# Four products of each chunk of a state-space scan move from VectorE to GpSimd, with a copy by ScalarE

## The chip, the cores and the metric

The kernel runs on one core of one Trainium2 chip. The metric is the device time of one execution in microseconds (us). A core has engines with a queue of instructions each, which run beside each other and wait for each other by semaphores: TensorE (PE in the profile; its weight loads are PEld), VectorE (DVE), ScalarE (ACT), GpSimd (POOL) and SyncE (SP), which here issues the transfers. SBUF is the memory on the chip, PSUM the banks into which TensorE writes its results.

## The reference

Four layers on an input of 2 x 1024 x 256: a Mamba layer, a bidirectional state-space layer and two attention layers. The change lies in the first two, in the scan that both have. For each of 512 channels and 16 states n it carries a state h through time:

```python
def step(h, inp):
    dt_t, B_t, C_t, u_t = inp
    dA = jnp.exp(dt_t[:, :, None] * A)
    h = h * dA + (dt_t * u_t)[:, :, None] * B_t[:, None, :]
    y = jnp.einsum('bdn,bn->bd', h, C_t)
    return (h, y)
```

dt, B, C and u come out of matrix products ahead of the scan (the chunk's "head": norms, projections, a convolution or its like, the step dt). The second layer does it once forward and once backward in time.

## The kernel before

**Tiling.** Channels lie on the partitions, in four blocks of 128, and time along the row. A chunk is 512 time steps of all channels (TC). There are 12: 0 to 3 are the first layer (two of each of the two batch entries), then for each entry two forward and two backward of the second layer: 4, 5 forward, 6, 7 backward, 8, 9 forward, 10, 11 backward. An odd chunk ("second") begins with the states that the one before it left in hlast. In a chunk there are 32 half-units h (HALVES): one state n of one pair of channel blocks, pair 0 for h of 0 to 15, pair 1 for h of 16 to 31. All 384 are numbered through as `at`.

**One half-unit** takes these steps; the names are functions, the lines those of the profile:

- TensorE, `spread` (L1556): one matmul that puts row n of B, the same on all partitions, into PSUM bank 2 + at % 2. It waits until that bank's last reader, the product of at - 2, is done.
- VectorE, `load` (L2121), called the product here: hbuf[at % 5] = (dt*u) times B out of that bank, 128x1024. It waits for dt*u (w_ready), the broadcast (bcast) and, since hbuf has 5 slots (RING), for the sums of at - 5 (summed).
- ScalarE, `decays` (L1928): exp(dt*A) into PSUM, two of 128x512.
- VectorE, `scan` (L2136): two scans of 128x512, in place in hbuf.
- ScalarE, `save` (L1936): in the even chunks, the last column of the states into hlast.
- GpSimd, the weighing (L1324): hbuf times row n of C, which SP has loaded into one of three slots of cbuf. It waits for that load (ld_c) and for the scans (scanned), in even chunks for `save` (saved).
- TensorE, `add_state` (L1576): adds the weighed states into PSUM banks 0 and 1, with matmuls by the identity. At h of 0 and 16 a product with D stands ahead of them (L1569), which waits until the banks are read out (y_free).

The sums of a pair are read out at h = 17 and at h = 1 of the next chunk: by VectorE's `gate` (L2144) for the first layer and the backward chunks, by ScalarE's `keep_sums` (L1941) for the forward ones.

**The order** is written out by hand, slot by slot, each engine its own:

```python
# TensorE
spread(at + 2); add_state(at - 2); side.up_to(h)
# VectorE
load(at + 1); scan(at); [gate]; side.up_to(h)
# ScalarE
decays(at, 0); save(at - 1); decays(at, 1); [keep_sums]; side.up_to(h)
# GpSimd
weigh(at); side.up_to(h)
```

`side` is the work on the next chunk's head: generators whose `yield` tells the slot at which a piece is issued. On GpSimd these are the convolution's sums (L1187 to L1193), the norm (L1203, L1205, slots 7 and 8), the addition of the skip (`skip`, L1211, L1213, L1215, slots 15, 18 and 21, for a batch entry's second layer), the split of B into three parts of 16 bits (`split_b`, L1221 at slot 23, L1229 at 24) and the step's dt and dt*u (`step_of` L1236, `input_of` L1242). Behind the split B's parts are stored and read back by SP's queue, on which the loads of C stand too. Because B is cut into three parts, one matmul with 48 rows adds them up again in PSUM.

Of the kernel before, what the change touches and what calls it, by code (L numbers as in the profile page):

```python
# [13 lines left out]
P = 128  # L14
# [4 lines left out]
NS = 16  # L19
# [6 lines left out]
KE = DI // P  # L26
# [125 lines left out]

class Beside:
# [22 lines left out]
def build(nc, x, cond_t, cols_in, rows_in, ada_w, ada_b, w0, w1, wdt, w23, mask2_row, mask2_col, mask3_row, mask3_col,  # L176
          out):
    ctx = ExitStack()
    with ctx:
# [17 lines left out]
        cbuf = sb("cbuf", [P, CRING, TC])  # L197
        hlast = sb("hlast", [P, KE, NS])
# [151 lines left out]
        bcast, dbu, decay = sem("bcast"), sem("dbu"), sem("decay")  # L350
# [808 lines left out]
        def _(pool):  # L1159
# [16 lines left out]
            def convolve(k):  # L1176

                c, w = WORK[k], ws[k % 2]
                yield 0
                if k >= 2:  # L1180
                    pool.wait_ge(dbu, HALVES * (k - 1))
                elif k == 1:
                    pool.wait_ge(ada_ready, 2)
                pool.wait_ge(taken_act, taken(G["xi", k, EP]))
                taps, ws_last = xi[:, EP, :], w[:, EP, :]
                at = C_CONVW + EP * CONV
                link(pool.tensor_scalar(ws_last, taps[:, 3:3 + TC], cols[:, at + 3:at + 4],  # L1187
                                        cols[:, C_CONVB + EP:C_CONVB + EP + 1], ALU.mult, ALU.add))
# [61 lines left out]

            def beside(j):
# [80 lines left out]
        def _(pe):  # L1332
# [215 lines left out]
            def spread(at):  # L1548
# [3 lines left out]
                if at >= 2:  # L1552
                    pe.wait_ge(dbu, at - 1)
# [55 lines left out]
        def _(act):  # L1609
# [67 lines left out]
            def step_in(k, e):  # L1677
# [6 lines left out]
                elif k >= 2:  # L1684
                    act.wait_ge(dbu, HALVES * (k - 1))
# [243 lines left out]

            def save(at):  # L1930
# [43 lines left out]
        def _(dve):  # L1974
# [149 lines left out]
            def scan(at):  # L2124
# [6 lines left out]
                dve.wait_ge(dbu, at + 1)  # L2131
# [145 lines left out]
```

## Time and profile before

| | |
|---|---|
| median of three runs | 2242.05 us |
| lowest and highest | 2237.53 and 2243.84 us |
| the profiled execution, its own time | 2237.73 us |
| its span, first to last instruction | 2235.9 us |
| of it the twelve chunks | 1475 us |
| mean granted clock of TensorE | 0.939 |
| busy share PE, DVE, ACT, POOL | 86, 83, 53, 51% |

The twelve chunks run from 89.1 us, when the first scan starts, to 1564.5. Ahead of them the first head is made, behind them follow the attention layers, in which GpSimd does next to nothing. A busy share is a mean over all of it and over engines that wait for each other in turn; which of them holds the others up has to be read place by place, from the chain that ended last and from what ended each wait. The timeline rows below give for an instruction (or several of one line in a row) its start in us from the beginning of the span, its duration in us, its engine and line, and in brackets the idle time of its engine just before it and what ended that.

### The profile page before, as it was taken

How to read it: one execution, taken by the hardware profiler on the slowest of the kernel's cores; microseconds unless marked ns; L12 is line 12 of the kernel's file. 1: busy time of each engine (PE TensorE's matmuls, PEld its weight loads, DVE VectorE, ACT ScalarE, POOL GpSimd, SP SyncE). 2: the span in 40 equal slices, each digit the busy share in tenths (PEclk: the TensorE clock that was granted, in tenths of full speed). 3: DMA queues.
4: the chain of work that ended last, by engine and by line, in shares of the span. 5: the costliest groups of instructions: out<-in, count | busy, mean ns of one | idle time of the engine just before them, and what ended most of it. 6: DMA issues, size and time to landing. Idle time of an engine off the chain costs nothing.

```text
span 2235.9 us, 19266 instructions
## 1 busy us (share of the span) xinstructions
PE 1934.1 (86%) x6016; PEld 773.0 (35%) x6016; DVE 1862.0 (83%) x2189; ACT 1194.1 (53%) x2143; POOL 1150.4 (51%) x584
## 2 busy tenths in 40 slices
PE   6688998989898889888888888899799779999986
PEld 2223433324343333333333333243563323333323
DVE  2667989899999999999999999998667488888813
ACT  2536455455556555544655555554451356666672
POOL 2466868778878777678788777776000000000000
PEclk9699999989999999989999999999996789999998
DMA  5141212122222222222222222322031053330001
GB/s 188 40 135 63 70 63 72 57 72 66 76 67 72 75 72 75 73 61 71 72 71 73 76 71 76 96 73 79 11 92 24 11 107 42 42 36 2 2 1 38
DMA packets 80714, 143.20 MB, mean 64 GB/s; under 512 B 14587, under 2 KB 19643, under 8 KB 80076
## 3 DMA queue, kind: packets, MB, share of 16 engines
q1 hardware_dynamic: 80612, 141.98, 22.7%
q8 instruction: 47, 0.77, 0.1%
q14 instruction: 55, 0.45, 0.1%
HBM read 132.34 MB, written 9.01 MB: 63 GB/s over the span
## 4 chain that ended last, share of the span: by engine, by line
PE 54%; DVE 23%; POOL 8%; ACT 6%; issue 6%; DMA 2%; SPq 1%; POOLq 0%; DVEq 0%; ACTq 0%
PE psum L1576 17%; DVE hbuf L2136 10%; PE psum L680 6%; POOL hbuf L1324 5%; PE psum L1411 5%; PE psum L666 4%; DVE hbuf L2121 4%; DVE gain L956 4%; PE psum L646 4%; PE psum L561 3%; PE psum L1556 2%; PE psum L1569 2%; PE psum L1438 2%; PE psum L1387 2%; PE psum L550 2%
## 5 line engine op out<-in xcount | busy, mean ns | idle before, releaser
L1324 POOL TENSOR_TENSOR hbuf<-hbuf,cbuf 128x1024 f32<-128x1024 f32 x384 | 902.3, 2357 | 364.2 <-DVE hbuf L2136 179.7
L1576 PE MATMUL psum<-hbuf,ident 128*128 128x512 f32 x1536 | 791.2, 639 | 147.3 <-POOL hbuf L1324 147.1
L1928 ACT ACTIVATE psum<-slots,cols 128x512 f32<-128x512 f32 x768 | 524.2, 687 | 411.8 <-DVE hbuf L2136 409.1
L2121 DVE TENSOR_TENSOR hbuf<-slots,psum 128x1024 f32<-128x1024 f32 x384 | 460.0, 1198 | 50.9 <-PE psum L1556 48.7
L2136 DVE TENSOR_TENSOR_SCAN hbuf<-psum,hlast,hbuf 128x512 f32<-128x512 f32 x384 | 470.1, 1265 | 21.8 <-ACT psum L1928 21.8
L2136 DVE TENSOR_TENSOR_SCAN hbuf<-psum,hbuf 128x512 f32<-128x512 f32 x384 | 447.1, 1204 | 12.1 <-ACT psum L1928 11.8
L1576 PEld LDWEIGHTS psum<-hbuf,ident 128*128 128x128 f32 x1536 | 273.4, 196 | 464.3 <-issue 276.6
L956 DVE TENSOR_REDUCE gain<-psum 128x1 f32<-128x512 f32 x512 | 314.4, 680 | 74.4 <-PE psum L646 74.2
L646 PE MATMUL psum<-slots 99*128 99x512 bf16 x512 | 212.6, 419 | 25.2 <-DVE gain L968 13.1
L511 POOL COPY wl<-hbuf 128x512 f32<-128x512 f32 x8 | 4.9, 616 | 443.0 <-PE psum L680 414.4
L666 PE MATMUL psum<-slots 102*128 102x512 bf16 x512 | 194.8, 388 | 6.4 <-ACT xn_flat L837 1.7
L837 ACT ACTIVATE slots<-psum 128x512 f32<-128x512 f32 x256 | 133.8, 623 | 69.4 <-PE psum L666 69.4
L1556 PE MATMUL psum<-bcs,pick 48*128 48x512 bf16 x384 | 150.9, 394 | 13.0 <-DVE hbuf L2121 10.7
L1556 PEld LDWEIGHTS psum<-bcs,pick 48*128 48x128 bf16 x384 | 35.7, 93 | 267.1 <-issue 167.4
L837 ACT ACTIVATE xn_flat<-psum 128x512 f32<-128x512 f32 x128 | 70.4, 606 | 80.4 <-PE psum L666 80.4
L666 PEld LDWEIGHTS psum<-slots 102*128 102x128 bf16 x512 | 49.5, 98 | 140.4 <-issue 49.2
L1411 PE MATMUL psum<-slots,wl 128*128 128x512 f32 x192 | 88.9, 592 | 0.0
L646 PEld LDWEIGHTS psum<-slots 99*128 99x128 bf16 x512 | 51.1, 100 | 100.8 <-DVE gain L956 68.7
L680 PE MATMUL psum<-slots,wl 128*32 128x512 f32 x512 | 66.9, 643 | 7.5 <-issue 7.5
L837 ACT ACTIVATE wl<-psum 128x512 f32<-128x512 f32 x128 | 70.8, 621 | 3.7 <-PE psum L666 3.7
L1936 ACT ACTIVATE hlast<-hbuf 128x2 f32<-128x2 f32 x192 | 39.2, 204 | 52.8 <-DVE hbuf L2136 52.5
L1387 PE MATMUL psum<-w_gated,slots 128*128 128x256 f32 x256 | 61.7, 387 | 6.1 <-DVE slots L2144 6.1
(261 smaller groups left out, 1949.7 us busy)
## 6 DMA issues: line engine op xcount, KB each, us to landing
cbuf<-scr_c SPq DMA_DIRECT2D x384, 256.0 KB, 3.1
slots<-scr_qk SPq DMA_DIRECT2D x96, 128.0 KB
scr_qk<-slots SPq DMA_DIRECT2D x10, 512.0 KB, 2.8
wl<-in_w SPq DMA_DIRECT2D x1, 3968.0 KB, 12.3
wl<-in_ada_w SPq DMA_DIRECT2D x1, 3584.0 KB
xt<-in_x SPq DMA_DIRECT2D x2, 1024.0 KB, 12.4
wl<-in_w SPq DMA_DIRECT2D x2, 1024.0 KB, 6.1
out<-xt SPq DMA_DIRECT2D x2, 1024.0 KB, 4.8
```

The costliest lines, as they stand in the source:

```text
L646: pe.matmul(psum[:, 4 + n % 4, :], st[0:K_MAX, 0, h, i * P:(i + 1) * P], st[0:K_MAX, 1, h, side * 512:side * 512 + 512], start=True, stop= ...
L666: pe.matmul(psum[:, 1 + n % 3, :], st[0:K_EXP, 1, h, i * P:(i + 1) * P], st[0:K_EXP, 0, h, a * 512:a * 512 + 512], start=True, stop=True). ...
L680: last = pe.matmul(psum[h * 32:h * 32 + 32, 0, :], v_quad[job % 2][:, ip * 2 + il, h, :], probs[g % 2][h][:, il * 512:il * 512 + 512], sta ...
L837: act.activation(probs[g % 2][h][:, il * 512:il * 512 + 512], psum[:, 1 + n % 3, :], ACT.Exp).then_inc(exped, 1)
L956: dve.tensor_reduce(half_max[:, n % 2, at:at + 1], psum[:, 4 + n % 4, :], AX.X, ALU.max).then_inc(maxed, 1)
L1324: pool.tensor_tensor(hs, hs, cbuf[:, at % CRING:at % CRING + 1, :].to_broadcast([P, 2, TC]), ALU.mult).then_inc(weighed, 1)
L1411: last = pe.matmul(ps, w[:, m, at:at + P], src[:, m, :], start=m == 0, stop=m == KD - 1)
L1556: pe.matmul(psum[:, 2 + at % 2, :], pick[:, n:n + 1].to_broadcast([3 * NS, P]), bcs[0:3 * NS, k % 2 * TC:(k % 2 + 1) * TC], start=True, st ...
L1576: last = pe.matmul(psum[:, q, :], ident[:, :], hbuf[:, at % RING, q, :], start=False, stop=n == NS - 1, skip_group_check=True)
L1928: act.activation(decay_bank(at, q), dts[k % 2][:, e, :], ACT.Exp, scale=coefficient(WORK[k], e, n)).then_inc(decay, 1)
L2121: dve.tensor_tensor(hbuf[:, at % RING, :, :], ws[k % 2][:, 2 * p:2 * p + 2, :], psum[:, 2 + at % 2:3 + at % 2, :].to_broadcast([P, 2, TC]) ...
L2136: dve.tensor_tensor_scan(hs, decay_bank(at, q)[:, way], hs, hlast[:, e, n:n + 1] if c.second else 0.0, ALU.mult, ALU.add).then_inc(scanned, 1)
```

## The change

GpSimd makes the products of half-units 3, 18, 21 and 24 of each chunk, 48 of the 384. As it doesn't read B out of the PSUM bank, ScalarE first copies the bank into a new buffer in SBUF, `bbuf`, of one slot. The copy stands behind the second decay of the slot, two half-units ahead of the one that needs it; GpSimd's product stands at the head of the same slot, ahead of that slot's weighing. VectorE's products of these half-units fall away, and its scans of them wait for a new semaphore, `dbu_pool`. The broadcast that follows into the same bank waits for the copy (`b_copied`) in place of the product. Other waits that counted products count those that VectorE still makes.

```diff
+def by_pool(at):
+    return at % HALVES in (3, 18, 21, 24)
+def loaded_by(at, pool):
+    return sum(by_pool(n) == pool for n in range(at + 1))
...
+        bbuf = sb("bbuf", [P, TC])
...
+            def load(at):
+                k, h = divmod(at, HALVES)
+                p = h // NS
+                pool.wait_ge(w_ready, k * KE + 2 * p + 2)
+                pool.wait_ge(b_copied, loaded_by(at, True))
+                if at >= RING:
+                    pool.wait_ge(summed, at - RING + 1)
+                pool.tensor_tensor(hbuf[:, at % RING, :, :], ws[k % 2][:, 2 * p:2 * p + 2, :],
+                                   bbuf[:, :].rearrange("p (o t) -> p o t", o=1).to_broadcast([P, 2, TC]), ALU.mult).then_inc(dbu_pool, 1)
...
                 for h in range(HALVES):
                     at = j * HALVES + h
+                    if by_pool(at + 2):
+                        load(at + 2)
                     pool.wait_ge(ld_c[at % CRING], 16 * (at // CRING + 1))
...
-                if at >= 2:
-                    pe.wait_ge(dbu, at - 1)
+                if at >= 2 and by_pool(at - 2):
+                    pe.wait_ge(b_copied, loaded_by(at - 2, True))
+                elif at >= 2:
+                    pe.wait_ge(dbu, loaded_by(at - 2, False))
...
+            def copy_b(at):
+                act.wait_ge(bcast, at + 1)
+                n = loaded_by(at, True)
+                if n > 1:
+                    act.wait_ge(dbu_pool, n - 1)
+                act.activation(bbuf[:, :], psum[:, 2 + at % 2, :], ACT.Identity).then_inc(b_copied, 1)
...
                     if at not in AHEAD:
                         decays(at, 1)
+                    if by_pool(at + 2):
+                        copy_b(at + 2)
...
-                dve.wait_ge(dbu, at + 1)
+                if by_pool(at):
+                    dve.wait_ge(dbu_pool, loaded_by(at, True))
+                else:
+                    dve.wait_ge(dbu, loaded_by(at, False))
...
-                    if at + 1 < TOTAL:
+                    if at + 1 < TOTAL and not by_pool(at + 1):
                         load(at + 1)
```

On GpSimd, chunk 4 from slot 17 to slot 23 (L1324, after it L1347, is the weighing; L1213 and L1215, after it L1223 and L1225, the skip; L1221, after it L1231, the split of B). Before:

```order
L1324 TENSOR_TENSOR hbuf<-hbuf,cbuf 128x1024 [waits saved,ld_c2]
L1213 TENSOR_TENSOR xn_flat<-xn_flat,wl 128x1024
L1324 TENSOR_TENSOR hbuf<-hbuf,cbuf 128x1024 [waits saved,ld_c0,pool_step]
L1324 TENSOR_TENSOR hbuf<-hbuf,cbuf 128x1024 [waits saved,ld_c1]
L1324 TENSOR_TENSOR hbuf<-hbuf,cbuf 128x1024 [waits saved,ld_c2]
L1215 TENSOR_TENSOR xt<-xt,xn_flat 128x1024
L1324 TENSOR_TENSOR hbuf<-hbuf,cbuf 128x1024 [waits saved,ld_c0]
L1324 TENSOR_TENSOR hbuf<-hbuf,cbuf 128x1024 [waits saved,ld_c1]
L1221 TENSOR_TENSOR wl<-wl,wdts 16x512 [waits taken_act,b_hi,weighed]
```

and after, with the new product as L1269:

```order
L1347 TENSOR_TENSOR hbuf<-hbuf,cbuf 128x1024 [waits saved,ld_c2]
L1223 TENSOR_TENSOR xn_flat<-xn_flat,wl 128x1024
L1269 TENSOR_TENSOR hbuf<-slots,bbuf 128x1024 [waits b_copied,summed,w_ready,pool_step]
L1347 TENSOR_TENSOR hbuf<-hbuf,cbuf 128x1024 [waits saved,ld_c0]
L1347 TENSOR_TENSOR hbuf<-hbuf,cbuf 128x1024 [waits saved,ld_c1]
L1347 TENSOR_TENSOR hbuf<-hbuf,cbuf 128x1024 [waits saved,ld_c2]
L1225 TENSOR_TENSOR xt<-xt,xn_flat 128x1024
L1269 TENSOR_TENSOR hbuf<-slots,bbuf 128x1024 [waits summed,b_copied,w_ready]
L1347 TENSOR_TENSOR hbuf<-hbuf,cbuf 128x1024 [waits saved,ld_c0]
L1347 TENSOR_TENSOR hbuf<-hbuf,cbuf 128x1024 [waits saved,ld_c1]
L1231 TENSOR_TENSOR wl<-wl,wdts 16x512 [waits taken_act,b_hi,weighed]
```

Two products have come in between the skip and the split, each ahead of the weighing of a half-unit two or three before its own; the order of the rest is as it was.

On VectorE, chunk 4, products 23 and 24 with the scans around them (L2121, after it L2156, is the product; L2136, after it L2174, the scan, which is named SCALAR_TENSOR_TENSOR here). Before:

```order
L2121 TENSOR_TENSOR hbuf<-slots,psum 128x1024 [waits summed,bcast]
L2136 SCALAR_TENSOR_TENSOR hbuf<-psum,hbuf 128x512 [waits decay,dbu]
L2136 SCALAR_TENSOR_TENSOR hbuf<-psum,hbuf 128x512 [waits decay]
L2121 TENSOR_TENSOR hbuf<-slots,psum 128x1024 [waits summed,bcast]
L2136 SCALAR_TENSOR_TENSOR hbuf<-psum,hbuf 128x512 [waits decay,dbu]
L2136 SCALAR_TENSOR_TENSOR hbuf<-psum,hbuf 128x512 [waits decay]
```

and after:

```order
L2156 TENSOR_TENSOR hbuf<-slots,psum 128x1024 [waits summed,bcast]
L2174 SCALAR_TENSOR_TENSOR hbuf<-psum,hbuf 128x512 [waits decay,dbu]
L2174 SCALAR_TENSOR_TENSOR hbuf<-psum,hbuf 128x512 [waits decay]
L2174 SCALAR_TENSOR_TENSOR hbuf<-psum,hbuf 128x512 [waits decay,dbu]
L2174 SCALAR_TENSOR_TENSOR hbuf<-psum,hbuf 128x512 [waits decay]
```

The scans of 22 and 23 now follow each other with no product between them.

## Rows read from the trace of the kernel before

**Rows 1.** page: busy time by engine (share of span); chain that ended last.
```profile
PE 1934.1 (86%) x6016; PEld 773.0 (35%) x6016; DVE 1862.0 (83%) x2189; ACT 1194.1 (53%) x2143; POOL 1150.4 (51%) x584
...
PE 54%; DVE 23%; POOL 8%; ACT 6%; issue 6%; DMA 2%; SPq 1%; POOLq 0%; DVEq 0%; ACTq 0%
```

**Rows 2.** page, costliest groups: operation and its count; busy, mean ns; idle before.
```profile
L1324 POOL TENSOR_TENSOR hbuf<-hbuf,cbuf 128x1024 f32<-128x1024 f32 x384 | 902.3, 2357 | 364.2 <-DVE hbuf L2136 179.7
...
L2121 DVE TENSOR_TENSOR hbuf<-slots,psum 128x1024 f32<-128x1024 f32 x384 | 460.0, 1198 | 50.9 <-PE psum L1556 48.7
...
L837 ACT ACTIVATE xn_flat<-psum 128x512 f32<-128x512 f32 x128 | 70.4, 606 | 80.4 <-PE psum L666 80.4
```

**Rows 3.** windows, the twelve chunks, sums of us and busy us.
```profile
sum 1475.40, PE 1310.54 PEld 510.62 DVE 1377.34 ACT 808.52 POOL 1116.10; mean PE 109.21 PEld 42.55 DVE 114.78 ACT 67.38 POOL 93.01
```

**Rows 4.** windows, thirteen TensorE stretches: us; busy PE, PEld, DVE, ACT, POOL; PEclk.
```profile
619.48:699.38 79.90, 79.90 (x225) 36.87 (x225) 77.58 (x78) 44.84 (x95) 66.64 (x31) 0.98 0.23 69
...
sum 532.90, PE 532.43 PEld 230.16 DVE 498.57 ACT 263.60 POOL 389.79; mean PE 40.96 PEld 17.70 DVE 38.35 ACT 20.28 POOL 29.98
```

**Rows 5.** timeline of VectorE, chunk 5, scan of half-unit 2.
```profile
738.65 2.46 DVE L2136 TENSOR_TENSOR_SCAN hbuf<-psum,hlast,hbuf 128x512 f32<-128x512 f32 x2 [2.44 <-ACT psum L1928]
```

**Rows 6.** timeline of VectorE, chunk 4, products 23 and 24.
```profile
691.79 1.22 DVE L2121 TENSOR_TENSOR hbuf<-slots,psum 128x1024 f32<-128x1024 f32 x1 [1.07 <-PE psum L1556]
...
695.75 1.22 DVE L2121 TENSOR_TENSOR hbuf<-slots,psum 128x1024 f32<-128x1024 f32 x1 [0.48 <-PE psum L1556]
```

**Rows 7.** timeline of VectorE, free-running products of chunks 1, 8 and 11.
```profile
325.50 1.20 DVE L2121 TENSOR_TENSOR hbuf<-slots,psum 128x1024 f32<-128x1024 f32 x1
...
326.61 2.45 DVE L2136 TENSOR_TENSOR_SCAN hbuf<-psum,hlast,hbuf 128x512 f32<-128x512 f32 x2
...
1098.59 1.21 DVE L2121 TENSOR_TENSOR hbuf<-slots,psum 128x1024 f32<-128x1024 f32 x1
...
1450.81 1.21 DVE L2121 TENSOR_TENSOR hbuf<-slots,psum 128x1024 f32<-128x1024 f32 x1
```

**Rows 8.** timeline of VectorE, chunk 3, the gate of the first half.
```profile
557.51 1.19 DVE L2144 TENSOR_TENSOR slots<-psum,slots 128x1024 f32<-128x1024 f32 x1
```

**Rows 9.** timeline of TensorE, chunk 4, two broadcasts and the sums between.
```profile
699.27 0.39 PE L1556 MATMUL psum<-bcs,pick 48*128 48x512 bf16 x1
...
699.59 1.98 PE L1576 MATMUL psum<-hbuf,ident 128*128 128x512 f32 x4
...
701.50 0.39 PE L1556 MATMUL psum<-bcs,pick 48*128 48x512 bf16 x1
```

**Rows 10.** timeline of GpSimd, chunk 4, waits, the split, weighing 27.
```profile
680.96 2.36 POOL L1324 TENSOR_TENSOR hbuf<-hbuf,cbuf 128x1024 f32<-128x1024 f32 x1 [0.54 <-ACT hlast L1936]
...
693.01 2.35 POOL L1324 TENSOR_TENSOR hbuf<-hbuf,cbuf 128x1024 f32<-128x1024 f32 x1 [2.63 <-ACT hlast L1936]
...
701.43 2.34 POOL L1324 TENSOR_TENSOR hbuf<-hbuf,cbuf 128x1024 f32<-128x1024 f32 x1 [1.46 <-ACT hlast L1936]
...
703.85 1.15 POOL L1221 TENSOR_TENSOR wl<-wl,wdts 16x512 f32<-16x512 f32 x1
...
714.06 2.36 POOL L1324 TENSOR_TENSOR hbuf<-hbuf,cbuf 128x1024 f32<-128x1024 f32 x1 [0.65 <-DMA cbuf<-scr_c]
```

**Rows 11.** timeline of GpSimd, chunk 8, the same waits.
```profile
1159.87 2.35 POOL L1324 TENSOR_TENSOR hbuf<-hbuf,cbuf 128x1024 f32<-128x1024 f32 x1 [0.66 <-ACT hlast L1936]
...
1171.04 2.35 POOL L1324 TENSOR_TENSOR hbuf<-hbuf,cbuf 128x1024 f32<-128x1024 f32 x1 [1.74 <-ACT hlast L1936]
...
1179.46 2.35 POOL L1324 TENSOR_TENSOR hbuf<-hbuf,cbuf 128x1024 f32<-128x1024 f32 x1 [1.46 <-ACT hlast L1936]
```

**Rows 12.** timeline of GpSimd, chunk 2, weighings from half-unit 20.
```profile
448.52 6.99 POOL L1324 TENSOR_TENSOR hbuf<-hbuf,cbuf 128x1024 f32<-128x1024 f32 x3 [1.50 <-ACT hlast L1936]
```

**Rows 13.** timeline of TensorE, chunk 4, sums of half-unit 28.
```profile
723.68 3.78 PE L1576 MATMUL psum<-hbuf,ident 128*128 128x512 f32 x4 [4.90 <-POOL hbuf L1324]
```

**Rows 14.** windows, TensorE alone, there: us, PE busy, PEclk, DMA, GB/s.
```profile
723.70:727.40 3.70, 3.70 (x5) 0.50 0.28 91
```

More of the change, by code:

```diff
@@ L349, in build @@
         diag_ready, conv_diag_ready, out_weights_ready = sem("diag_ready"), sem("conv_diag_ready"), sem("out_weights_ready")
-        bcast, dbu, decay = sem("bcast"), sem("dbu"), sem("decay")
+        bcast, dbu, dbu_pool, decay = sem("bcast"), sem("dbu"), sem("dbu_pool"), sem("decay")
+        b_copied = sem("b_copied")
         scanned, weighed, summed = sem("scanned"), sem("weighed"), sem("summed")
@@ L1180, in convolve @@
                 if k >= 2:
-                    pool.wait_ge(dbu, HALVES * (k - 1))
+                    pool.wait_ge(dbu, loaded_by(HALVES * (k - 1) - 1, False))
                 elif k == 1:
@@ L1684, in step_in @@
                 elif k >= 2:
-                    act.wait_ge(dbu, HALVES * (k - 1))
+                    act.wait_ge(dbu, loaded_by(HALVES * (k - 1) - 1, False))
                 ps, bias = take("dt", k, e), cols[:, column:column + 1]
@@ L1764, in head @@
                     if k >= 2:
-                        act.wait_ge(dbu, HALVES * (k - 1))
+                        act.wait_ge(dbu, loaded_by(HALVES * (k - 1) - 1, False))
                     elif k == 1:
```

## The prediction

> **What bounds the kernel now.** I read the page first: VectorE is busy for 83% of the span and TensorE's matmuls for 86%, and yet the chain that ended last runs through TensorE for 54% and through VectorE for only 23% [rows 1]. In the twelve chunks VectorE is busy for 1377 of 1475 us [rows 3], so it looks like the bound. The chain says otherwise, and I followed it chunk by chunk, since all that counts is whether a product that leaves VectorE lies on it.
>
> A chunk has 32 half-units; "scan u" and "product u" are those of half-unit u of a chunk. Where no other engine holds VectorE, a product starts and 1.11 us later its next scan (325.50 and 326.61 in [rows 7]); with the two scans that is some 3.4 us a half-unit. TensorE takes 2.23 us for a half-unit's broadcast and sums, 699.27 to 701.50 [rows 9], and more where matmuls of the next chunk's head stand beside them: there its broadcasts, and the products that wait for them, come 3.96 us apart, 691.79 and 695.75 [rows 6]. In such a stretch TensorE is late and VectorE waits. The table of stretches shows what to look for: in 619.48 to 699.38 the matmul time equals the stretch, and over the thirteen stretches that I cut out of the chain it is 532 of 533 us [rows 4]. They hold half-units 16 to 24 of nearly every chunk, and also 2 to 17 of chunk 2 and 2 to 23 of chunk 4.
>
> A second kind of place is the start of a chunk behind a forward one (5, 6, 9, 10): scan 2 waits 2.44 us for a decay [rows 5] that stands in ScalarE's queue behind the copy of the sums, and that copy waits for TensorE.
>
> **The change, part by part.** *Removed:* 48 products (4 in each of 12 chunks) from VectorE, each worth 1.11 us on its clock, 53.3 us in all; the mean row, 1.198 us, has the overlap with the scan in it [rows 2]. What of it lies on the chain:
> - Product 3 (it stands ahead of scan 2). In 5, 6, 9 and 10 the wait of rows 5 swallows it. In 0 to 4 and 7 TensorE's stretch begins at the gate just before it, or runs already. In 8 and 11 VectorE runs on without a wait until GpSimd, or TensorE, takes over [rows 7]: two gains of 1.1.
> - Product 18 (ahead of scan 17, which the gate of the first half follows). In 3 and 7 nothing holds VectorE, the gate starts without idle time [rows 8], and it moves up by 1.1; elsewhere the gate, or the copy of the sums, waits for TensorE.
> - Products 21 and 24 (ahead of scans 20 and 23): inside TensorE's stretches, except in chunk 1, where VectorE runs free from scan 22 on [rows 7]: one gain of 1.1 for 24.
>
> In 3 and 7 I keep 0.3 of the 1.1 (the ends are 0 and 1.1): the sums of 16, which the gate lets go, also need the weighing of 16, and that comes one product of GpSimd later, behind the skip's L1211 in the same slot. The gains are 1.1 + 1.1 + 1.1 + 0.3 + 0.3 = 3.9 us.
>
> *Added on ScalarE:* 48 copies of 128x512 out of PSUM, 0.61 us each by the row of that form [rows 2], 29 us. Over a ScalarE that is busy for 53% of the span [rows 1] their length costs nothing. Their place may: the copy waits for the broadcast of two half-units on, with the rest of the slot and the next decays queued behind it. Where TensorE is late, scan u-1 started one product (1.1 us) after that broadcast; now a copy and a decay come first, 0.6 + 0.7, some 0.2 us more. These are TensorE's stretches, where the broadcast after it binds anyhow, so I count 0; the other end is 48 x 0.2 = 10 us.
>
> *Added on GpSimd:* 48 products. No row shows this one, but the weighing has its form (128x1024, two operands in SBUF, one of them broadcast): 2.357 us [rows 2]. From below nothing speaks for less, from above the same row is the nearest; I take it. That is 113 us, 9.4 a chunk, over an engine that is busy for 51% of the span [rows 1]. What counts is the room between the new product and the next place where GpSimd is on the chain. That place, in the even chunks, is L1221, the split of B: ScalarE's part, L1229, the store of B's parts, and on SP's queue behind that the load of C for half-unit 27, for which the weighing of 27 waits 0.65 us (714.06 in [rows 10]); then four operations of the step, the weighing of 28, TensorE, and with it the start of the next chunk.
> - Chunk 4: from L1211 to L1221 GpSimd is idle for 0.54 + 2.63 + 1.46 = 4.63 us [rows 10]. The products 18, 21 and 24 all fall in: 3 x 2.36 = 7.07. L1221 comes 2.4 us late, and nothing behind it gives that back: +2.4.
> - Chunk 8, the same work: 0.66 + 1.74 + 1.46 = 3.86 us of room [rows 11]: +3.2.
> - Chunk 2: behind the convolution's operations GpSimd waits 1.50 us before the weighing of 20 [rows 12], which TensorE waits for. Product 21 goes in ahead of it: 2.36 - 1.50 = 0.9, with 0.3 from ScalarE's order: +1.2.
> - Chunks 0, 6 and 10: product 24 falls into a wait for TensorE: 0. The odd chunks don't have that chain: 0.
>
> *Waits:* scan u now waits for GpSimd's product. By the same counts it is done half a microsecond or more ahead of need, but for 21 in chunk 2 and 24 in 4 and 8, which the prices above hold. GpSimd's product waits for the ring slot of u-5, with the weighing of u-2 queued behind it and TensorE waiting for that; the sums of u-5 end before the copy does in all twelve chunks: 0.
>
> **Sum:** -3.9 + 6.8 = +2.9 us. The profiled execution took 2237.7 us around its span of 2235.9, at the low end of the runs; their median is 2242.05. 2237.7 + 2.9 = 2240.6; set on the median, with which the next runs will be compared, **2245 us**. A measurement of this kernel tells about 0.3% (6.7 us) from no change, so this is none.
>
> **The rivals.**
> *The relief goes through.* If VectorE's waits for TensorE were only the echo of a late VectorE, all 53 us come off: 2242 - 53 = 2189. For it: 1377 of 1475 us. Against it: the waits end at a TensorE whose matmuls fill the stretches [rows 4]. Half of it, 27 us and 2215, comes out if the long waits shrink and only the short ones stay. The Trainium skill (Perfetto Trace Analysis, Identifying the Most-Contended Engine) says to optimize first the engine of the highest occupancy, and not to judge TensorE by its matmul time; with weight loads busy for 35% of the span it would name VectorE here and make it 2189. The chain of this trace speaks against that rule. Chances: 0.05 for all, 0.13 for half.
>
> *GpSimd becomes the bound (slower).* One mechanism: its products pile up ahead of L1221, TensorE waits for the weighings of 22 and 23, and its clock falls. After a wait of 4.90 us for GpSimd four matmuls took 3.78 us [rows 13] at a granted clock of 0.50 [rows 14], the lower of its two levels (1.2 GHz), where 699.59 to 701.50 is 1.91 [rows 9]: 1.8 more. It decides where that wait grows to 2 or 3 us, about what I find in 4 and 8. Price: the sum's 2.9, 3 x 1.8 for the clock in 2, 4 and 8, 2 x 1.5 if 3 and 7 don't catch up either, and the 0.6 gained there: 12 us, 2254. Chance 0.26.
>
> **How the numbers follow.** Forecast 0.56, GpSimd the bound 0.26, half of the relief 0.13, all of it 0.05. So faster 0.18, within 0.3% 0.56, slower 0.26. The range leaves out the two cases of relief (0.18). Its low end has every bound on the good side, 1.1 in all five gains (5.5) and no loss, against the profiled execution: 2237.7 - 5.5 = 2232. Its high end reaches past 2254 for a part of the copies' 10: 2260. The forecast's own range is 2238 to 2252.
>
> **What would show it.** Right: VectorE's busy time falls by about 57 us, and its idle time ahead of products (for TensorE) and scans (for ScalarE) grows by nearly as much; the stretches of rows 4 keep their length; the split of B in chunks 4 and 8 comes 2 to 3 us later against the chunk's start, and these two chunks are longer by that; 1 and 11 are shorter by 1. Wrong: one of 5, 6, 9 and 10 is shorter by over 1 us, so that rows 5 was misread; the new product takes other than 2.3 to 2.4 us; the granted clock of chunk 4 or 8 falls by more than 0.02.

## The result, and the profile after

The changed kernel takes 2246.14 us (median of 20 runs, 2243.68 to 2252.67) against 2242.24 for the kernel before (20 runs): a ratio of 1.0022, 95% interval 1.0014 to 1.0031, or +4.9 us (3.1 to 7.0). (The ratio is not that of the medians: these differ by 3.9 us, the means by 5.0.) The forecast was 2245, no change that a measurement can tell, with a range of 2232 to 2260. So the number held, in part by luck. Most of its steps held too; two gains were mis-sized, in chunks 4 and 11, and cancelled each other, and half of the measured difference or more is in no term of the sum.

The page of the kernel after, busy time by engine and the chain that ended last (against [rows 1]):

```profile
PE 1940.1 (87%) x6016; PEld 774.6 (35%) x6016; DVE 1810.9 (81%) x2141; ACT 1213.3 (54%) x2191; POOL 1259.4 (56%) x632
...
PE 53%; DVE 22%; POOL 10%; issue 6%; ACT 6%; DMA 2%; SPq 1%; POOLq 0%; DVEq 0%; ACTq 0%
```

VectorE lost 51 us of work and the span grew by 6.5. On the chain VectorE's share fell by one point, TensorE's by one, and GpSimd's rose by two; a second profile of the unchanged kernel has 55, 21 and 9% there, so shifts of a point or two on the chain say nothing. The costliest groups say where VectorE's time went (line, engine, operation and count, then busy time, mean ns, and the idle time ahead with what ended it):

```profile
L1347 POOL TENSOR_TENSOR hbuf<-hbuf,cbuf 128x1024 f32<-128x1024 f32 x384 | 900.7, 2356 | 236.5 <-ACT hlast L1969 110.3
...
L2174 DVE TENSOR_TENSOR_SCAN hbuf<-psum,hlast,hbuf 128x512 f32<-128x512 f32 x384 | 470.3, 1267 | 43.7 <-ACT psum L1953 43.7
L2174 DVE TENSOR_TENSOR_SCAN hbuf<-psum,hbuf 128x512 f32<-128x512 f32 x384 | 447.4, 1207 | 60.5 <-ACT psum L1953 54.0
...
L2156 DVE TENSOR_TENSOR hbuf<-slots,psum 128x1024 f32<-128x1024 f32 x336 | 403.1, 1200 | 38.1 <-PE psum L1581 37.1
...
L1269 POOL TENSOR_TENSOR hbuf<-slots,bbuf 128x1024 f32<-128x1024 f32 x48 | 113.1, 2356 | 25.3 <-ACT bbuf L1961 23.4
...
L1961 ACT ACTIVATE bbuf<-psum 128x512 f32<-128x512 f32 x48 | 28.5, 594 | 87.5 <-PE psum L1581 87.5
```

The same groups of scans on the page of the kernel before:

```profile
L2136 DVE TENSOR_TENSOR_SCAN hbuf<-psum,hlast,hbuf 128x512 f32<-128x512 f32 x384 | 470.1, 1265 | 21.8 <-ACT psum L1928 21.8
L2136 DVE TENSOR_TENSOR_SCAN hbuf<-psum,hbuf 128x512 f32<-128x512 f32 x384 | 447.1, 1204 | 12.1 <-ACT psum L1928 11.8
```

VectorE now stands idle for 43.7 + 60.5 us ahead of the scans and for 38.1 ahead of the products; before it was 21.8 + 12.1 and 50.9, the last of these in [rows 2]. So VectorE waits 57.5 us more, where I had forecast nearly 57; its busy time fell by 51.1, where I had forecast 57. The wait has moved from the product to the scan: where the product is gone, the scan is the first to meet a late TensorE, by way of a decay that stands in ScalarE's queue behind the copy (L1961), and the copies waited 87.5 us for TensorE's broadcasts. GpSimd's product costs 2.356 us, as the weighing does. The scans, the products and the weighings have the mean times that they had before, to 3 ns, so none of these instructions got longer here by the two engines' working side by side. The sums over the twelve chunks, to be read against [rows 3]:

```profile
sum 1481.87, PE 1316.41 PEld 511.89 DVE 1325.78 ACT 827.73 POOL 1225.04; mean PE 109.70 PEld 42.66 DVE 110.48 ACT 68.98 POOL 102.09
```

So all of the 6.5 us lies in the chunks: 1475.4 became 1481.9.

### The profile page after: what moved, and what is told of

It is laid out like the page before. It is cut to its first block, busy times and chain, and to the rows that moved or that the text cites. A ratio compares the mean times of both kernels' runs of the same rounds, so it can differ in the third digit from the quotient of the medians.

```text
span 2242.4 us, 19371 instructions
## 1 busy us (share of the span) xinstructions
PE 1940.1 (87%) x6016; PEld 774.6 (35%) x6016; DVE 1810.9 (81%) x2141; ACT 1213.3 (54%) x2191; POOL 1259.4 (56%) x632
## 4 chain that ended last, share of the span: by engine, by line
PE 53%; DVE 22%; POOL 10%; issue 6%; ACT 6%; DMA 2%; SPq 1%; POOLq 0%; DVEq 0%; ACTq 0%
PE psum L1601 17%; DVE hbuf L2174 10%; POOL hbuf L1347 6%; PE psum L690 6%; PE psum L1434 4%; PE psum L676 4%; DVE gain L966 4%; PE psum L656 4%; DVE hbuf L2156 4%; PE psum L571 3%; PE psum L1581 2%; PE psum L1410 2%; PE psum L1461 2%; PE psum L1594 2%; PE psum L560 2%
## 5 line engine op out<-in xcount | busy, mean ns | idle before, releaser
L1347 POOL TENSOR_TENSOR hbuf<-hbuf,cbuf 128x1024 f32<-128x1024 f32 x384 | 900.7, 2356 | 236.5 <-ACT hlast L1969 110.3
L2174 DVE TENSOR_TENSOR_SCAN hbuf<-psum,hlast,hbuf 128x512 f32<-128x512 f32 x384 | 470.3, 1267 | 43.7 <-ACT psum L1953 43.7
L2174 DVE TENSOR_TENSOR_SCAN hbuf<-psum,hbuf 128x512 f32<-128x512 f32 x384 | 447.4, 1207 | 60.5 <-ACT psum L1953 54.0
L2156 DVE TENSOR_TENSOR hbuf<-slots,psum 128x1024 f32<-128x1024 f32 x336 | 403.1, 1200 | 38.1 <-PE psum L1581 37.1
L1581 PE MATMUL psum<-bcs,pick 48*128 48x512 bf16 x384 | 151.7, 396 | 12.3 <-DVE hbuf L2156 10.4
L1269 POOL TENSOR_TENSOR hbuf<-slots,bbuf 128x1024 f32<-128x1024 f32 x48 | 113.1, 2356 | 25.3 <-ACT bbuf L1961 23.4
L656 PEld LDWEIGHTS psum<-slots 99*128 99x128 bf16 x512 | 51.1, 100 | 100.9 <-DVE gain L966 68.8
L1961 ACT ACTIVATE bbuf<-psum 128x512 f32<-128x512 f32 x48 | 28.5, 594 | 87.5 <-PE psum L1581 87.5
```

Of the source, the lines that this page charges most:

```text
L656: pe.matmul(psum[:, 4 + n % 4, :], st[0:K_MAX, 0, h, i * P:(i + 1) * P], st[0:K_MAX, 1, h, side * 512:side * 512 + 512], start=True, stop= ...
L1347: pool.tensor_tensor(hs, hs, cbuf[:, at % CRING:at % CRING + 1, :].to_broadcast([P, 2, TC]), ALU.mult).then_inc(weighed, 1)
L1581: pe.matmul(psum[:, 2 + at % 2, :], pick[:, n:n + 1].to_broadcast([3 * NS, P]), bcs[0:3 * NS, k % 2 * TC:(k % 2 + 1) * TC], start=True, st ...
L2156: dve.tensor_tensor(hbuf[:, at % RING, :, :], ws[k % 2][:, 2 * p:2 * p + 2, :], psum[:, 2 + at % 2:3 + at % 2, :].to_broadcast([P, 2, TC]) ...
L2174: dve.tensor_tensor_scan(hs, decay_bank(at, q)[:, way], hs, hlast[:, e, n:n + 1] if c.second else 0.0, ALU.mult, ALU.add).then_inc(scanned, 1)
```

## The experiments

Twelve further runs stand beside the kernel before. Times are medians; the ratio is to the runs of before on the same chip, whose medians were 2241.50 us for the first row and for relief, copies and products, 2241.22 for the three half-unit rows and the short fillers, and 2240.11 for the other four. Three rows look different by the two measures: relief alone is 2.1 us above before by the medians and 0.2 below by the ratio, half-unit 3 alone and the nine other chunks are each 1.1 above by the medians and 3.8 and 3.6 by the ratio. The executions of each of these three spread over 9 to 11 us.

| kernel | us | ratio | 95% interval |
|---|---|---|---|
| the change again | 2246.31 | 1.0022 | 1.0012 to 1.0032 |
| the kernel before again | 2241.07 | 1.0007 | 0.9998 to 1.0016 |
| relief alone | 2243.55 | 0.9999 | 0.9987 to 1.0012 |
| copies alone | 2241.90 | 1.0007 | 0.9997 to 1.0018 |
| GpSimd's products alone | 2250.55 | 1.0040 | 1.0024 to 1.0055 |
| half-unit 3 alone | 2242.28 | 1.0017 | 1.0006 to 1.0029 |
| half-unit 18 alone | 2245.27 | 1.0017 | 1.0008 to 1.0026 |
| half-units 21 and 24 alone | 2244.74 | 1.0023 | 1.0014 to 1.0033 |
| chunks 2, 4 and 8 alone | 2246.50 | 1.0030 | 1.0018 to 1.0042 |
| all chunks but 2, 4 and 8 | 2241.16 | 1.0016 | 1.0005 to 1.0027 |
| short fillers on TensorE | 2241.86 | 0.9997 | 0.9987 to 1.0007 |
| long fillers on TensorE | 2242.73 | 1.0016 | 1.0005 to 1.0027 |

The same from one profile each: by how many us a chunk, from its first scan to that of the next (chunk 11: to its last scan), is longer than in the first profile of before. The fillers are left out.

| chunk | 0 | 1 | 2 | 3 | 4 | 5 | 6 | 7 | 8 | 9 | 10 | 11 |
|---|---|---|---|---|---|---|---|---|---|---|---|---|
| the change | 0.0 | -1.0 | 1.5 | -0.3 | 0.7 | -0.3 | 1.6 | 0.2 | 1.9 | -0.3 | 1.7 | 1.1 |
| the change again | 0.2 | -1.0 | 1.5 | -0.2 | 0.3 | -0.3 | 1.6 | 0.2 | 1.8 | -0.2 | 1.7 | 1.1 |
| before again | 1.4 | 0.0 | 0.0 | 0.0 | 0.0 | 0.0 | 0.0 | 0.0 | 0.2 | -0.1 | 1.9 | 1.1 |
| relief | -0.1 | -1.0 | 0.9 | -0.5 | -1.8 | -0.4 | 1.6 | -0.5 | -0.2 | -0.5 | 1.3 | 2.7 |
| copies | 0.2 | 0.0 | 0.1 | -0.1 | -1.0 | 0.4 | 0.4 | 0.0 | 0.0 | 0.0 | -0.1 | 0.4 |
| products | -0.1 | 0.0 | 1.9 | 1.7 | 0.9 | -0.4 | 1.3 | 1.6 | 2.5 | 0.4 | 0.4 | 1.4 |
| 3 | 1.2 | 0.0 | 0.2 | -0.1 | -2.1 | -0.5 | 1.2 | 0.3 | -1.3 | -0.4 | 1.3 | 2.7 |
| 18 | 0.2 | 0.0 | 0.2 | -0.3 | 0.9 | -0.4 | 1.7 | 0.1 | 1.6 | -0.2 | 1.8 | 1.1 |
| 21 and 24 | 0.2 | -1.0 | 2.9 | -0.3 | -0.3 | -0.4 | 1.3 | 0.4 | 1.3 | -0.2 | 1.8 | 1.1 |
| chunks 2, 4, 8 | 0.2 | 0.0 | 1.0 | -0.5 | 0.3 | -0.4 | 1.5 | 0.4 | 1.8 | -0.3 | 1.6 | 1.1 |
| all but 2, 4, 8 | -0.8 | -0.6 | 0.0 | -0.4 | -1.2 | 0.5 | 0.4 | 2.2 | 0.2 | 0.5 | 0.4 | -0.3 |

**Relief, copies and products apart.** Three kernels each take one part of the change. Main lines of each edit, against the changed kernel; the rest is left out (...):

```diff
 relief alone: products left out, no copy, no product on GpSimd
-                if by_pool(at):
-                    dve.wait_ge(dbu_pool, loaded_by(at, True))
+                if by_pool(at):
+                    if at >= RING:
+                        dve.wait_ge(summed, at - RING + 1)
...
 copies alone: VectorE keeps its products
+                if by_pool(at):
+                    dve.wait_ge(b_copied, loaded_by(at, True))
...
-                    if at + 1 < TOTAL and not by_pool(at + 1):
+                    if at + 1 < TOTAL:
...
 products alone: into a spare buffer, VectorE keeps its own
-                pool.tensor_tensor(hbuf[:, at % RING, :, :], ws[k % 2][:, 2 * p:2 * p + 2, :],
+                pool.tensor_tensor(spare[:, :, :], ws[k % 2][:, 2 * p:2 * p + 2, :],
...
```

> VectorE's products of half-units 3, 18, 21 and 24 are left out (all but the very first 3), and nobody makes them: no copy, no product on GpSimd; the scan of such a half-unit works on what the slot holds. It is the relief of VectorE alone. By my sum it is worth 3.9 us at most 5.5: chunks 1, 8 and 11 shorter by 1.1 each, 3 and 7 by up to 1.1, the others within 0.4; 2238. By the rival, that the waits of VectorE are only the echo of a late VectorE, it is worth half or all of 53 us: 2215 or 2189.

Measured 0.9999: no gain. VectorE's work in this kernel is as small as in the changed one, and it waits more (page of the relief alone, busy time, and two of the costliest groups):

```profile
PE 1940.7 (87%) x6016; PEld 775.7 (35%) x6016; DVE 1811.9 (81%) x2142; ACT 1192.5 (53%) x2143; POOL 1149.4 (51%) x584
...
L2169 DVE TENSOR_TENSOR_SCAN hbuf<-psum,hbuf 128x512 f32<-128x512 f32 x384 | 446.5, 1206 | 31.4 <-ACT psum L1949 31.4
L2150 DVE TENSOR_TENSOR hbuf<-slots,psum 128x1024 f32<-128x1024 f32 x337 | 404.7, 1201 | 69.7 <-PE psum L1577 68.1
```

With nothing added anywhere, 50 us less work on VectorE buy nothing: even the good end of the interval, 2.9 us, is a seventeenth of them. That ends the rival of the relief, half of it included. My own 3.9 lies just outside the interval too. By chunk the profile shows both halves of this nothing: chunks 6, 10 and 11 are longer by 5.6 us together, the other nine shorter by 4.1, of which 1.8 lie in chunk 4, where I had forecast none.

> ScalarE's 48 copies alone: VectorE still makes all products, out of PSUM, and waits for the copy where there is one; GpSimd has nothing new. By my sum 0, with 10 us as the other end: 2242 to 2244. If the copies with their wait for the broadcast are what costs chunks 6 and 10 (scan 17 waited 1.5 us for a decay there), these two are longer by 1 to 1.7 us, and the total by 4 to 10: 2246 to 2252.

Measured 1.0007, an interval that holds no change and ends at 4.0 us. Chunk 6 is longer by 0.4 and chunk 10 shorter by 0.1. A cost of the copies isn't seen, as I had it; one below 4 us isn't ruled out by the times alone.

> GpSimd's 48 products alone, at their places and with waits for the broadcast, w and the ring slot, but into a spare buffer (dt*u times dt*u of one block, result in bfloat16); VectorE still makes all products and its scans wait for the spare one too. By my sum the pile-up ahead of the split of B costs 1.2, 2.4 and 3.2 us in chunks 2, 4 and 8, 6.8 in all, with no gains against it: 2249. If GpSimd costs nothing and the loss of the changed kernel is ScalarE's or the clock's, it is within 2 us of before: 2240 to 2244.

Measured 1.0040, 9 us (5.4 to 12.3). The spare product took 2.13 us and not 2.36 (it writes bfloat16 and reads no bbuf), so this is if anything low. Chunks 2 and 8 lose 1.9 and 2.5, chunk 4 only 0.9. Chunks 3 and 7 lose 1.7 and 1.6, which I had only in the rival; but there it was to come behind product 18, and in the profile all of it has come by the scan of half-unit 1. Of the three parts, GpSimd's products are the only one that costs anything by itself.

**By chunk.**

```diff
 def by_pool(at):
-    return at % HALVES in (3, 18, 21, 24)
+    return at // HALVES in (2, 4, 8) and at % HALVES in (3, 18, 21, 24)
```

and the same with `not in (2, 4, 8)`.

> The four products go to GpSimd in chunks 2, 4 and 8 alone (12 products, 12 copies). By my prediction's steps all losses are here: +1.2, +2.4 and +3.2, less 1.1 for product 3 of chunk 8: +5.7, 2247. By the profiles so far (product and copy against the relief alone) 2 is longer by 1 to 2, 4 by 0 to 2, 8 by 1.5 to 2: +3 to 6, 2244 to 2247. If the pile-up ahead of the split of B doesn't matter and the loss is spread over all chunks, a quarter of 4.9: 2243.

> The four products go to GpSimd in the other nine chunks (36 products, 36 copies). By my prediction's steps only gains are here: 1.1 in 1 and 11, 0.3 in 3 and 7: -2.8, 2239. If the loss is spread over all chunks, three quarters of 4.9: 2246. If the long low stretches of 6, 10 and 11 belong to every changed program: -2.8 + 1.6 + 1.7 + 2.2, 2245.

Chunks 2, 4 and 8 alone cost 1.0030, 6.7 us (4.0 to 9.4): a quarter of the products costs as much as all of them. That rules out a loss that is spread evenly. The other nine chunks together cost 1.0016, 3.6 us (1.1 to 6.1), where I had a gain of 2.8: a miss. In its profile chunk 7 is 2.2 longer, with a loss of 2.8 by half-unit 5, and the gains elsewhere are eaten by that. But the execution profiled, 2238.46 us, was the shortest of its twelve; what made the longer ones, up to 2249.90, no profile shows. The two parts add up to 10.3 us where the whole costs 4.9, so the totals can't be shared out among the chunks.

**By half-unit.**

```diff
 def by_pool(at):
-    return at % HALVES in (3, 18, 21, 24)
+    return at % HALVES == 3
```

and the same with `== 18` and with `in (21, 24)`.

> Only half-unit 3 of each chunk goes to GpSimd (12 products, 12 copies). By my prediction's steps it gains 1.1 us in chunks 8 and 11 and nothing is lost: 2240. By the clock theory, read from the second profile of the change and from the relief alone, TensorE comes to its waits for GpSimd and for the gate a few tenths of a us earlier and stays at the lower clock one step longer: chunks 6 and 10 longer by 1.3 to 1.7 us each, with a low stretch of 6.8 us at half-unit 14 (before 3.4), chunk 11 longer by 1 to 2.7, 8 shorter by 1.1: 2244 to 2246.

> Only half-unit 18 (12 products, 12 copies). It stands behind the waits of half-unit 17 in chunks 6 and 10, so by both theories these two stay within 0.4 us of before there. By my prediction's steps: 0.3 to 1.1 us gained in 3 and 7; in 4 and 8 one product of 2.36 us has 4.63 and 3.86 us of room ahead of the split of B, so nothing is lost: 2240 to 2242. If the copy behind the decays of slot 16 is what cost 6 and 10, they are longer by 1.5 each here: 2245.

> Only half-units 21 and 24 (24 products, 24 copies). By my prediction's steps: chunk 1 shorter by 1.1; chunk 2 longer by 1.2; chunk 4, with 2.63 + 1.46 us of room for two products, longer by 0.6; chunk 8, with 1.74 + 1.46, by 1.5; the rest 0: 2242 + 2.2 = 2244. If the room doesn't count (GpSimd catches up behind the split), 4 and 8 are 0 and it is 2242.

All three are slower by some 0.2%, and the three don't add up to the change: 3.8, 3.8 and 5.2 us against 4.9. Each of their profiles has 4.2 to 5.2 us more in chunks 6, 10 and 11, as the change has (4.4). For half-units 21 and 24 I had expected 1.2, 0.6 and 1.5 in chunks 2, 4 and 8 and measured 2.9, -0.3 and 1.3. In chunk 2 TensorE's sums of half-unit 19 ran at the lower of its two clock levels there, and not in the changed kernel, behind much the same waits (half-units 21 and 24 alone, then the change):

```profile
449.53 3.76 PE L1601 MATMUL psum<-hbuf,ident 128*128 128x512 f32 x4 [0.31 <-POOL hbuf L1347]
```

```profile
448.70 1.98 PE L1601 MATMUL psum<-hbuf,ident 128*128 128x512 f32 x4 [0.31 <-POOL hbuf L1347]
```

Without these 1.8 us chunk 2 would have lost some 1.1.

Two comparisons are worth more than the totals. Half-unit 3 alone has the gain without the pile-up; chunks 2, 4 and 8 alone have both. The difference is the pile-up: chunk 2, 1.0 - 0.2 = 0.8 us; chunk 4, 0.3 + 2.1 = 2.4; chunk 8, 1.8 + 1.3 = 3.1. I had 1.2, 2.4 and 3.2. Chunks 4 and 8 in both kernels, half-unit 3 alone first (columns: stretch and length in us, busy time of PE, PEld, DVE, ACT and POOL with their counts, PEclk, DMA share, GB/s):

```profile
612.80:729.00 116.20, 108.70 (x289) 46.43 (x288) 112.93 (x118) 68.87 (x141) 100.69 (x49) 0.99 0.26 74
1090.99:1206.70 115.71, 100.69 (x241) 39.52 (x240) 112.86 (x118) 67.49 (x135) 100.78 (x49) 0.97 0.24 74
```

```profile
611.53:730.12 118.59, 109.29 (x289) 46.36 (x288) 109.67 (x115) 69.95 (x144) 107.88 (x52) 0.97 0.24 72
1092.59:1211.44 118.85, 101.42 (x241) 39.48 (x240) 109.77 (x114) 68.54 (x138) 107.94 (x52) 0.96 0.23 72
```

GpSimd's three further products add 7.2 us, VectorE has 3.1 to 3.3 less, and the chunks are longer by 2.4 and 3.1. Not all of that is the pile-up: PEclk, the granted clock, is lower too, 0.97 against 0.99 and 0.96 against 0.97. The sums of half-unit 28 in chunk 4, half-unit 3 alone first:

```profile
723.93 3.57 PE L1601 MATMUL psum<-hbuf,ident 128*128 128x512 f32 x4 [4.89 <-POOL hbuf L1347]
```

```profile
724.62 3.78 PE L1601 MATMUL psum<-hbuf,ident 128*128 128x512 f32 x4 [4.89 <-POOL hbuf L1347]
```

Against the chunk's start they begin 2.0 us later, in chunk 8 2.8; the remaining 0.4 and 0.3 come behind, where TensorE stays at the lower level a little longer. That makes 5.6 us of pile-up and 0.7 of the clock.

The second comparison is half-unit 18 in chunk 8, for which I had said nothing is lost as 2.36 fits into 3.86 us of room. It lost 1.6 us, and the timeline of TensorE in that kernel shows where most of it went:

```profile
1159.21 1.98 PE L1594 MATMUL psum<-slots,wl 128*128 128x512 f32 x4
1162.31 1.98 PE L1601 MATMUL psum<-hbuf,ident 128*128 128x512 f32 x4 [1.12 <-POOL hbuf L1347]
```

The product stands ahead of the weighing of 16, and TensorE, whose matmuls fill the rest of that stretch, waits 1.12 us for that weighing, where before it didn't wait at all. GpSimd's later idle time gives nothing of it back.

**Chance, or the program?** Chunks 6, 10 and 11 are longer by 1 to 3 us in most of these kernels, also where nothing in them was edited.

> The changed kernel once more, for a second profile. In the first one chunks 2, 6, 8, 10 and 11 are longer than before by 1.5, 1.6, 1.9, 1.7 and 1.1 us, and of these I had expected a loss only in 2 and 8. In 6 and 10 the stretch of TensorE at its lower clock that begins about half-unit 14 is 6.8 us long and not 3.4, and chunk 11 has a low stretch behind its first gate that was not there before. If these three losses come from the new order of the work (the copy in ScalarE's queue, the product in GpSimd's), they return: 6, 10 and 11 longer by 1 to 2 us each, with low stretches at the same half-units. If they are chance of one execution, the low stretches lie elsewhere and two of the three chunks are within 0.5 us of before. Time by either: 2244 to 2249.

> The kernel before once more, for a second profile. Seven kernels, with quite different edits, show chunks 6 and 10 longer by 1.2 to 1.8 us and chunk 11 by 1.1 to 2.7 than the first profile of before, with TensorE's low stretch at half-unit 14 of 6.8 us in place of 3.4 and one behind the first gate of 11; the copies alone, and half-unit 17's fillers in 6, don't. If that first profile was a lucky execution of before, this one has the long low stretches in at least two of 6, 10 and 11, and its span is 3 to 6 us above 2235.9. If the stretches belong to the program, it repeats the first: 6, 10 and 11 within 0.4 us, span 2236 to 2238.

By the table five kernels, not seven, have the loss in all three of 6, 10 and 11: the change, the relief, and the three by half-unit; the products alone have it in 6 and 11. The change repeats itself to 0.4 us in every chunk. The kernel before does not: its second execution has chunks 10 and 11 longer by 1.9 and 1.1, about what the change showed there (1.7 and 1.1), and chunk 6 as it was. Sums of half-units 13 and 14 of chunk 10 on TensorE in that second execution, and then the same place in the first one:

```profile
1380.24 3.78 PE L1576 MATMUL psum<-hbuf,ident 128*128 128x512 f32 x4 [4.23 <-POOL hbuf L1324]
...
1384.48 2.92 PE L1576 MATMUL psum<-hbuf,ident 128*128 128x512 f32 x4
```

```profile
1377.92 3.37 PE L1576 MATMUL psum<-hbuf,ident 128*128 128x512 f32 x4 [4.24 <-POOL hbuf L1324]
...
1381.55 1.98 PE L1576 MATMUL psum<-hbuf,ident 128*128 128x512 f32 x4
```

The wait is the same, 4.2 us; behind it the first execution runs about one group of sums at the lower of TensorE's two clock levels, and the second nearly two. So the losses of 10 and 11 can come without any change. That the change has no part in them isn't shown: both of its profiles have them, and all 31 executions of the changed kernel took 2243.68 us or more, where 13 of the 50 of the unchanged one beside them took less than 2240. The change may make the rule of what was the exception. Chunk 6 is another matter. Two stretches of TensorE there (us, PE busy, PEclk, DMA, GB/s), before and after:

```profile
899.50:902.90 3.40, 2.89 (x4) 0.50 0.22 77
902.90:906.30 3.40, 3.40 (x9) 1.00 0.32 116
```

```profile
899.20:902.60 3.40, 2.73 (x4) 0.50 0.22 77
902.60:906.00 3.40, 3.40 (x6) 0.50 0.31 108
```

(0.50 is 1.2 GHz of 2.4.) In both profiles of the change, and also with only chunks 2, 4 and 8 edited, 6 is longer by 1.5 to 1.6. In both profiles of before it isn't, and with the nine other chunks edited, 6 among them, it is 0.4. So, as far as single profiles tell, the longer stretch in 6 doesn't need the edits in 6; here it came with those in 2, 4 and 8, and it came with each half-unit alone and with the relief alone too. What decides it no run shows.

**Fillers.** If the lower clock costs that much, keeping TensorE busy in its waits should pay. Both kernels repeat the broadcast ahead of a wait (`fill_of` gives how often), the first for part of the wait, the second for nearly all of it.

```diff
+                for _ in range(fill_of(at)):
+                    pe.matmul(psum[:, 2 + at % 2, :], pick[:, n:n + 1].to_broadcast([3 * NS, P]),
+                              bcs[0:3 * NS, k % 2 * TC:(k % 2 + 1) * TC], start=True, stop=True)
                 pe.matmul(psum[:, 2 + at % 2, :], pick[:, n:n + 1].to_broadcast([3 * NS, P]),
```

> The kernel before, with TensorE kept busy in two kinds of wait for GpSimd: the broadcast of each chunk's half-unit 0 (chunks 1 to 11) and that of half-unit 17 of chunks 6 and 10 is made 13 times instead of once, 12 times for nothing (the same values into the same bank, ahead of the wait of 4.2 to 4.9 us that stands there). It measures what the lower clock costs by itself. If the low stretches behind these waits cost what the matmuls in them show (sums of 3.78 us instead of 1.98, in all 2.4 us at each of 11 chunk ends, 1.4 in 6 and 10), it is 2242 - 29 = 2213, with no low stretch at half-units 29 or 30. If the time of TensorE there is hidden, or the fillers don't hold the clock: 2240 to 2246.

> The kernel before with nearly the whole of TensorE's waits filled: the broadcast ahead of the wait is made 19 more times at half-unit 0 of chunks 1 to 11, 17 more at 17 of 6 and 10, 12 more at 4 of 3, 7 and 11 and at 12 of 8, 4 at 4 of 4, 25 at 24 of 0, for nothing. Twelve left 2.1 us of the 4.7 unfilled, and the clock fell all the same. If filling the wait holds the clock, sums behind it take 1.98 us and not 3.78 and the chunk ends gain 2.4 us each: 2242 - 26 = 2216, faster than either kernel. If the clock falls whatever the fillers do, or the fillers run over the wait's end: 2241 to 2248.

Neither pays: 0.9997 and 1.0016. The end of chunk 5 with the long fillers (L1565), TensorE's timeline and then its windows (us, PE busy, PEclk, DMA, GB/s):

```profile
835.19 4.90 PE L1565 MATMUL psum<-bcs,pick 48*128 48x512 bf16 x19
839.89 0.63 PE L1567 MATMUL psum<-bcs,pick 48*128 48x512 bf16 x1
840.45 3.78 PE L1587 MATMUL psum<-hbuf,ident 128*128 128x512 f32 x4
```

```profile
835.20:837.40 2.20, 2.20 (x11) 1.00 0.10 34
837.40:840.10 2.70, 2.70 (x11) 0.74 0.00 0
840.40:844.20 3.80, 3.80 (x6) 0.50 0.28 98
```

The wait is gone, TensorE issues without a pause from 835.2 on, and its clock falls in the midst of the fillers. The sums take 3.78 us, as they do in [rows 13]. None of these kernels beats the kernel before.

## Why the prediction was right, and where it was not

- **What bounds the kernel.** Right. The relief alone measures 0.9999. That VectorE is busy for 93% of the chunks did not make it the bound; the chain, which gives it 23% of the span, was the better guide.
- **The copies, 0.** Right as far as measured: 1.0007 with 1 in the interval. I had reckoned that TensorE binds where the copies stand; in the kernel after, ScalarE's idle time ahead of them, 87.5 us, is all put down to TensorE's broadcasts.
- **GpSimd's product, 2.357 us.** Right: 2.356.
- **The pile-up, 6.8 us.** Nearly right in size (0.8 + 2.4 + 3.1 = 6.3 by the two kernels above, 5.6 without the clock's part) and only half right in its place. The step said that the delay is paid at the split of B. The split does come late. In chunk 8, GpSimd's timeline from the skip to the split, it is 32.7 us (1152.78 to 1185.51) after and 29.8 (1152.10 to 1181.89) before, so 2.9 us, where I had 3.2. (Against the chunk's start, as the prediction's sign had it, it is 1.8 us later in chunk 8 and 0.4 in chunk 4, since gains lie ahead of it there; the chunks are longer by 1.9 and 0.7.)

```profile
1152.78 2.35 POOL L1221 TENSOR_TENSOR xn_flat<-xn_flat,rows 128x1024 f32<-128x1024 f32 x1
...
1185.51 1.15 POOL L1231 TENSOR_TENSOR wl<-wl,wdts 16x512 f32<-16x512 f32 x1
```

```profile
1152.10 2.37 POOL L1211 TENSOR_TENSOR xn_flat<-xn_flat,rows 128x1024 f32<-128x1024 f32 x1
...
1181.89 1.15 POOL L1221 TENSOR_TENSOR wl<-wl,wdts 16x512 f32<-16x512 f32 x1
```

  But TensorE had waited already: 1.12 us for the weighing of 16 and 1.19 for that of 22, both in the kernel after in chunk 8, so that its stretch there did not keep its length, as I had expected, but grew by 1.4 us:

```profile
1159.93 1.98 PE L1601 MATMUL psum<-hbuf,ident 128*128 128x512 f32 x4 [1.12 <-POOL hbuf L1347]
...
1183.17 1.98 PE L1601 MATMUL psum<-hbuf,ident 128*128 128x512 f32 x4 [1.19 <-POOL hbuf L1347]
```

  The room that I counted on GpSimd is room only from the view of the split. For 18 alone, where it promised a loss of 0, it was wrong.
- **The gains, 3.9 us.** Chunk 1: -1.0 where I had -1.1. Chunk 8: -1.3 with half-unit 3 alone, -1.1 expected. Chunk 3: -0.3, as expected. Chunk 11: mis-sized. The scans of 2 to 4 do come 1.1 earlier, but TensorE, which has the gate and its sums behind it, takes over at half-unit 5, and -0.3 is left in the one kernel where no low stretch lies there (all chunks but 2, 4 and 8). Chunk 4: missed. I put product 3 at 0; with half-unit 3 alone the chunk is shorter by 2.1, and by 1.0 to 1.2 in kernels that leave VectorE's products there (the copies; the nine other chunks), so at most 0.9 to 1.1 is the product's. The other 1.0 to 1.2 goes with the clock: the product with D behind the first gate ran at the lower level before and doesn't after (first row before, second after), in both profiles of the change.

```profile
619.48 3.68 PE L1569 MATMUL psum<-slots,wl 128*128 128x512 f32 x4 [1.21 <-DVE slots L2144]
```

```profile
619.21 1.98 PE L1594 MATMUL psum<-slots,wl 128*128 128x512 f32 x4 [1.14 <-DVE slots L2182]
```

- **What was not in the sum.** -1.0 - 1.3 - 0.3 - 0.3 - 0.9 + 6.3 is +2.5. With the 1.1 that the clock gave back in chunk 4 it is +1.4, and chunk 4's own terms, -1.1 - 0.9 + 2.4, make the +0.4 that the two profiles show there (0.7 and 0.3). The measured +4.9 has 2.4 to 3.5 more. The candidates are the longer low stretches, 1.6 in chunk 6, 1.7 in 10 and 1.4 in 11 (from -0.3 to 1.1), seen in both profiles of the change. For 10 and 11 it stays open how much of that the unchanged kernel pays too, on the mean of its runs; it paid 1.9 and 1.1 in one of two profiles. The first profile of before, from which I started, has neither, and its time is 4 us below the median. Setting the sum on the median and not on that profile was the choice that kept the number. The sum knew nothing of these stretches, so that it came within about 1 us of the median is luck.
- **The rival of the bound GpSimd.** In chunk 4 its first half came true: from the skip to 713.5 GpSimd has hardly an idle moment, as its timeline after shows, against the waits of [rows 10]:

```profile
671.23 2.36 POOL L1221 TENSOR_TENSOR xn_flat<-xn_flat,rows 128x1024 f32<-128x1024 f32 x1
673.66 2.36 POOL L1269 TENSOR_TENSOR hbuf<-slots,bbuf 128x1024 f32<-128x1024 f32 x1
675.98 6.97 POOL L1347 TENSOR_TENSOR hbuf<-hbuf,cbuf 128x1024 f32<-128x1024 f32 x3
...
708.83 4.66 POOL L1347 TENSOR_TENSOR hbuf<-hbuf,cbuf 128x1024 f32<-128x1024 f32 x2
714.46 2.34 POOL L1347 TENSOR_TENSOR hbuf<-hbuf,cbuf 128x1024 f32<-128x1024 f32 x1 [0.98 <-DMA cbuf<-scr_c]
```

  The fall of the clock that I had priced for 2, 4 and 8 stayed out there: 4 and 8 have a granted clock of 0.97 and 0.96 after, 0.96 and 0.95 before. The waits there were 1.12 and 1.19 us, not the 2 to 3 that I had asked for. Nor does the length of a wait decide it alone: at chunk 11's first gate the product with D ran at the upper level behind a wait of 2.94 us before, and at the lower one behind 2.55 after.

```profile
1450.95 1.98 PE L1569 MATMUL psum<-slots,wl 128*128 128x512 f32 x4 [2.94 <-DVE slots L2144]
```

```profile
1456.06 3.39 PE L1594 MATMUL psum<-slots,wl 128*128 128x512 f32 x4 [2.55 <-DVE slots L2182]
```

  The clock fell in 6, from 0.96 to 0.94, where I hadn't looked for it. Chunk 6 before and after (windows: busy PE, PEld, DVE, ACT, POOL; PEclk, DMA, GB/s):

```profile
845.30:962.40 117.10, 103.49 (x226) 37.43 (x225) 109.45 (x98) 67.25 (x127) 86.78 (x43) 0.96 0.24 73
```

```profile
845.40:964.10 118.70, 105.06 (x225) 37.77 (x224) 105.10 (x95) 69.01 (x131) 96.22 (x47) 0.94 0.23 72
```

The Trainium skill (Perfetto Trace Analysis, Identifying the Most-Contended Engine) would have had VectorE relieved first, by its busy share. The relief alone, at 0.9999, disagrees for this kernel.

## What to carry to other kernels

An engine that is busy for 93% of a stage may still be worth nothing to relieve; leave the work out altogether in one run before building the detour. When work goes to an engine with idle time, ask of each instruction which wait stands directly behind it in that queue: the idle time two instructions on belongs to somebody else. And terms of 1 or 2 us can be read chunk by chunk in a profile, but a total has to be set against a second profile of the unchanged kernel, and a profile against the spread of all the runs that it was picked from.

## What the runs showed of the hardware

Two executions of the same unchanged program differ by 1.9 us in one chunk, 1.5 of it where behind the same wait of 4.2 us TensorE stays at the lower clock for one group of sums or for nearly two. And matmuls without a pause in a wait did not keep the clock up: in the fillers it went from 1.00 through 0.74 to 0.50 with TensorE busy for the whole of the time. The fillers were bfloat16 matmuls on 48 rows; whether others would hold it was not tried.
